# Seven additions of a running total moved from VectorE to accumulating transfers issued by GpSimd

**Trace summary.** The page is one execution under the profiler, slowest core; times in us unless marked ns, Lnnn a source line. Parts: engine busy times, 40 slices in busy tenths (PEclk is TensorE's granted clock), DMA queues, the critical chain, the costliest instruction groups (busy, mean ns, idle before and its releaser), DMA issues.

```text
span 259.3 us, 4734 instructions; the slowest of 8 cores (254.9 to 259.3 us)
## 1 busy us (share of the span) xinstructions
PE 228.5 (88%) x1718; PEld 174.2 (67%) x1718; DVE 192.1 (74%) x491; ACT 160.1 (62%) x279; POOL 32.6 (13%) x66
## 2 busy tenths in 40 slices
PE   6889989999799968898885898999999999779991
PEld 6534323344354947697874797887988888559991
DVE  2798598999998983999775999640495433399975
ACT  2178599777985745586863776634503242559993
POOL 2500600000010041004320024210000000000041
PEclk9999799999999988999999999999899999999999
DMA  6996244000225000000000000000000000000002
GB/s 140 284 312 183 91 152 162 1 3 3 81 83 162 4 0 1 0 3 1 4 0 0 0 3 0 4 0 0 0 3 0 0 3 1 0 0 4 0 3 81
DMA packets 4759, 11.46 MB, mean 44 GB/s; under 512 B 384, under 2 KB 2432, under 8 KB 4608
## 3 DMA queue, kind: packets, MB, share of 16 engines
q1 hardware_dynamic: 4736, 11.16, 14.3%
HBM read 10.63 MB, written 0.52 MB: 43 GB/s over the span
## 4 chain that ended last, share of the span: by engine, by line
PE 36%; DVE 32%; issue 16%; ACT 11%; POOL 2%; DMA 1%; DVEq 0%; ACTq 0%; POOLq 0%; SPq 0%
DVE gat_y L287 9%; PE psum L764 7%; PE psum L1082 5%; DVE gat_t L303 3%; PE psum L1110 3%; PE psum L1105 3%; DVE clip_high L645 3%; ACT att_wt L1167 2%; PE psum L247 2%; DVE att_wt L1279 2%; POOL ln_rstd L137 2%; PE psum L570 2%; DVE ln_stats L116 1%; DMA x<-in_x 1%; PE psum L997 1%
## 5 line engine op out<-in xcount | busy, mean ns | idle before, releaser
L1279 DVE SCALAR_TENSOR_TENSOR att_wt<-att_wt,clip_high 128x1024 f32<-128x1024 f32 x32 | 37.7, 1219 | 5.5 <-ACT att_wt L1167 5.5
L1167 ACT ACTIVATE att_wt<-psum,bounds 128x1024 f32<-128x1024 f32 x32 | 34.0, 1115 | 6.6 <-PE psum L1082 6.4
L473 PE MATMUL psum<-gat_H,gat_prT 128*128 128x128 f32 x256 | 31.9, 278 | 0.1
L450 PE MATMUL psum<-ident,gat_pr 128*128 128x128 f32 x192 | 25.6, 276 | 6.1 <-ACT gat_pr L384 6.1
L473 PEld LDWEIGHTS psum<-gat_H,gat_prT 128*128 128x128 f32 x256 | 29.9, 192 | 0.7 <-ACT gat_prT L391 0.3
L137 POOL TENSOR_TENSOR ln_rstd<-ln_var_eps,minus_half 128x1 f32<-128x1 f32 (+2 forms) x21 | 18.6, 887 | 82.9 <-DVE ln_var_eps L124 82.8
L764 PE MATMUL psum<-fc_H,clip_high 128*128 128x257 f32 x128 | 28.8, 380 | 0.0
L384 ACT ACTIVATE gat_pr<-gat_t,gat_shift 128x1024 f32<-128x1024 f32 x16 | 18.4, 1151 | 15.3 <-DVE gat_shift L307 8.5
L450 PEld LDWEIGHTS psum<-ident,gat_pr 128*128 128x128 f32 x192 | 21.1, 141 | 8.8 <-ACT gat_pr L384 8.6
L764 PEld LDWEIGHTS psum<-fc_H,clip_high 128*128 128x128 f32 x128 | 24.1, 190 | 3.3
L391 ACT ACTIVATE gat_prT<-psum 128x1024 f32<-128x1024 f32 x24 | 24.2, 1009 | 0.0
(11 more groups left out here) (170 smaller groups left out, 406.7 us busy)
## 6 DMA issues: line engine op xcount, KB each, us to landing
adj<-in_adjT SPq DMA_DIRECT2D x8, 512.0 KB, 7.4
adj<-in_adj SPq DMA_DIRECT2D x8, 512.0 KB, 3.4
later<-in_later SPq DMA_DIRECT2D x1, 1421.5 KB, 13.9
x<-in_x SPq DMA_DIRECT2D x2, 256.0 KB, 3.7
out_x<-x SPq DMA_DIRECT2D x4, 128.0 KB, 1.8
first<-in_first SPq DMA_DIRECT2D x1, 257.0 KB, 4.7
```

The source lines that it names most:

```text
L450: last = pe.transpose(self.turned(t)[:, j * P:(j + 1) * P], self.m["pr"][:, t % 3, j * P:(j + 1) * P], self.w["ident"])
L473: last = pe.matmul(self.acc(t), self.m["prT"][:, t % 2, j * P:(j + 1) * P], self.H[:, j, 0:F], start=(j == 0), stop=(j == NT - 1))
L1167: act.activation(self.wt[:, u % WT_RING, 2 * p:2 * p + 2, :], self.scores[:, 2 * p:2 * p + 2, :], ACT.Exp, bias=self.w["minus_clip"][:], s ...
L1279: dve.scalar_tensor_tensor(out=wt, in0=wt, scalar=LOWEST_WEIGHT, in1=high, op0=ALU.max, op1=ALU.min).then_inc(self.wt_made, 1)
```

**Old kernel.**

- Time, median of 3 runs: 260.77 us
- The profiled execution: its time / the span of its slowest core: 261.11 us / 259.3 us
- Spans of the 8 cores: 254.9 to 259.3 us
- Busy: TensorE, VectorE, ScalarE, GpSimd: 228.5, 192.1, 160.1, 32.6 us
- VectorE, the clipping of the weights (L1279), 32 instructions: 37.7 us, 1219 ns each
- Transfers by GpSimd: none

**Computes.**

```python
def _L0_gnn_ref(x, adj_matrix, Wq, bq, Wk, bk, Wv, bv, Wo, bo, gamma, beta):
    ...
    scores = jnp.einsum('bhnd,bhjcd->bhnjc', q, kc) / jnp.sqrt(jnp.asarray(Dh, dtype=q.dtype))
    scores = jnp.clip(scores, -10.0, 10.0)
    mask = adj_matrix.reshape(N, Nc, CHUNK)[None, None]
    scores = jnp.where(mask == 0, jnp.asarray(-10.0, scores.dtype), scores)
    attn = jax.nn.softmax(scores, axis=-1)          # over the 128 keys of one chunk
    ctx = jnp.einsum('bhnjc,bhjcd->bhnd', attn, vc)   # sums over the chunks j too
    ctx = ctx.transpose(0, 2, 1, 3).reshape(B, N, Dout)
    out = ctx @ Wo.T + bo
    out = out + x
    ...
h = jnp.maximum(_layernorm(x, axis=-1), 0.0)
x = x + _L0_gnn_ref(h, adj, ...)
```

**Patch.** The additions whose number is below `ADDS_BY_DMA` = 7, all those of the first half of the queries, leave VectorE. In their place GpSimd issues, one after the other, a transfer from `part` to `total` that adds to its destination, waits for it to land, and then raises `added` by one. GpSimd does this behind its setup work and ahead of the reciprocal roots of the norms. The three additions of the second half's first group stay on VectorE.

```diff
+ADDS_BY_DMA = 7
 ADDS = [7, 10]
...
         self.added = c.sem(f"{tag}_added")
+        self.add_landed = c.sem(f"{tag}_add_landed")
...
     def vector_add(self, dve, g, i):
 
-        if (g, i) in TOTAL_OF:
+        if (g, i) in TOTAL_OF or part_number(g, i) < ADDS_BY_DMA:
             return
         n = part_number(g, i)
         self.wait_used(dve, ("R", g, i))
...
         self.gpsimd_setup(pool)
+        self.gpsimd_adds(pool)
         second, third = (HALF_TILES, NT - LAST), (NT - LAST, NT)
...
+    def gpsimd_adds(self, pool):
+
+
+        for g, (_, units) in enumerate(GROUPS[:2]):
+            for i in range(units):
+                if (g, i) in TOTAL_OF:
+                    continue
+                n = part_number(g, i)
+                self.wait_used(pool, ("R", g, i))
+                pool.dma_start(self.total[:, 0, :], self.part[:, n % PARTS, :],
+                               accum_op=ALU.add).then_inc(self.add_landed, 16)
+                pool.wait_ge(self.add_landed, 16 * (n + 1))
+                pool.sem_inc(self.added, 1)
```

**Effect.** New time over old: 1.027, so slower.

The changed kernel takes 267.75 us (median of 4 runs, 266.92 to 268.34) against 260.86 us before (median of 4 runs, 259.54 to 261.09): a ratio of 1.027, 95% interval 1.023 to 1.032. It is slower by 6.9 us. The forecast was 262.3 us with a range up to 267.5 us.

The account below looks back on a forecast made before the run. VectorE was taken as tightest, TensorE and ScalarE nearly full; TensorE waits in order for seven serial transfers. 260.8 + 1.5 us for the later projection, nothing for VectorE's relief, gave 262.3 us, range 258.4 to 267.5.

Parts of the forecast that it names:

- the start of the chain: First of the seven serial transfers: predicted to start when the first part is made, at 46.1 + 0.68 = 46.8 us.
- the length of its transfers: Each accumulating 256 KB transfer with issue and wait: 3.3 to 4.3 us, likeliest 3.8, seven times before the first half's projection.
- The relief of VectorE: Seven additions, 4.8 us, leave VectorE; TensorE's idle time from 40 to 80 us caps the gain at 2.7 us.
- its faster case: Additions take 3 us or less, chain through by 68 us, relief up to 2.7 us: 258.1 us; over 1% faster, chance 0.15.
- the forecast's own 1.5 us: First half's output projection predicted at 46.8 + 7 x 3.8 = 73.4 us, 1.5 us later than before, with TensorE standing still there.

**Why the prediction was wrong.**

The forecast was slower by 1.5 us, and the kernel became slower by 6.9 us. The direction and the mechanism held: a serial chain that ends after TensorE is ready for the output projection of the first half. Of the sum, two terms were mis-sized, the start of the chain a little and the length of its transfers much, and one term, the clock behind the wait, was missing.

**The main cause.** The seven additions form a serial chain: GpSimd waits for each transfer to land before it issues the next, because all of them add into the same tile. The chain ran from 45.74 to 75.95 us, 30 us for what VectorE did in 4.8 us, and TensorE, which had nothing left ahead of the projection at 70.15 us, stood 5.94 us for it (core 3, as all single figures below). With the chain shortened alone (each transfer a quarter of the size) the kernel took 260.97 us, a ratio of 1.000 to before; with three of the seven additions as transfers 260.63 us; with all seven transfers at full size beside VectorE's additions and nobody waiting for them 261.02 us, against 260.95 us for the kernel before (25 runs). So it is the wait for the chain's end, and not the traffic nor the issuing. The Trainium skill, "DMA: Bandwidth & Descriptors", section "Rules for kernel authors", says that an accumulating transfer reads its destination and writes it later with nothing holding the bytes in between, and that one waits for the earlier one's semaphore. The kernel does so; no run here left the wait out.

**The length of a transfer: right while undisturbed, wrong at the end.** The prediction took 3.8 us for one addition: 2.3 us for a plain transfer of 256 KB, 0.5 to 1.0 us for reading the destination, 0.5 to 1 us for issue and the wait between two. Measured, a plain copy by GpSimd lands in 2.3 us, the addition adds 1.0 us, and 0.53 to 0.6 us pass between a landing and the next issue: a period of 3.85 to 3.9 us. That the sum came so close is partly luck: no row stood behind the last two terms, and the one transfer of 256 KB on the page before, the load of `x` at the start, took 3.7 us and not 2.3.

The term was then used for all seven. The first two periods were 4.2 and 4.1 us, and the last two 5.1 and 5.2 us (landings of 4.56 and 5.05 us; on other cores up to 6.3). The chain took 30.35 us up to the projection in place of 7 x 3.8 = 26.6, which is 3.75 us of the error; 2.8 of them are the last two periods.

Why some transfers land late is not shown. The last two ran beside 512 KB loads of the mask, issued at 66.5 and 70.5 us when ScalarE's mask work lets them go, and every landing above 5.2 us in the changed kernel has such a load beside it; since the kernel before issues its own at 68.4 and 72.4 us, the overlap could have been seen in advance. But on core 1 the last two transfers ran beside the same loads and landed in 3.31 us, and on cores 4 and 6 the second and fourth took 4.1 to 5.2 us with no mask load under way. No run took the loads away.

The same page of the Trainium skill, section "Anatomy of one DMA — SWDGE (gpsimd) path", fits 2.0 us + bytes / 436e3 to a transfer issued by GpSimd, which is an estimated 2.6 us for 256 KB and 2.15 us for 64 KB. The measured 2.3 us of the plain copy of 256 KB lies a little under it, the measured 3.3 us of the adding one above it. The 2.3 to 2.4 us of the adding one of 64 KB lie a little above it too, and bear out that most of a transfer is fixed.

**The clock: missing.** The prediction ended its sum at the wait. Behind the stand the granted clock was 0.50, the level of 1.2 GHz, for about 4 us, and the stretch from the projection to the end of the attention grew from 18.92 to 20.85 us. With 48 transposes put ahead of the wait, five cores had the clock at 1.00 behind it and took 18.9 to 19.0 us for this stretch, so the low clock was worth about 1.9 us on core 3. The kernel's own time did not fall in that run (267.54 us), since on its slowest cores TensorE still stood for 1.0 to 2.3 us behind the transposes, and on most of them the chain was longer. On the core of the changed kernel that stood least, 2.81 us, the loss behind the wait was 1.1 us. The Trainium skill, "TensorE: Matmul & The Clock Gate", "Part 1: The HAM clock gate", says that the engine's clock has two states and falls to half after idling; the traces agree, 0.50 after 5.9 us of standing. A short stand went either way: behind the 48 transposes one core lost the full clock after standing 1.91 us and another kept it after 2.17.

**The relief of VectorE: overrated.** The prediction gave it nothing in its sum and up to 2.7 us in its faster case, which is all the idle time of TensorE from 40 to 80 us. It was not asked what that idle time waited for. One wait ends at VectorE, ahead of the transposes of the second group's reciprocals; the others, 0.39, 0.38, 1.08 and 0.36 us, end at ScalarE (2.7 us in all). Core 3 before and, second, after (start us, us, line, tiles, count, and in brackets how long TensorE stood and for whom):

```profile
55.60 0.63 PE L1028 MATMUL psum<-ident,att_recT 128*128 128x128 f32 x4 [0.50 <-DVE att_recT L1351]
```

```profile
53.68 0.66 PE L1030 MATMUL psum<-ident,att_recT 128*128 128x128 f32 x4
```

The wait of 0.50 us is gone after the change, and those of 0.39, 0.38 and 1.08 us for ScalarE ahead of the projection are unchanged. TensorE began its last work ahead of the projection 25.37 us after the first product in place of 25.91, and with three of the additions as transfers the projection itself came after 25.86 us in place of 26.40: 0.54 us both times, for 4.8 us and 2.1 us of work taken off an engine that was 97% busy from 60 to 80 us. A busy share of 97% said that VectorE had work queued, not that the others waited for it: TensorE started its scores every 3.6 us from 56.2 to 63.4 us before and from 54.3 to 61.5 us after, with its own instructions back to back in both. After the change VectorE simply waits in the freed time (0.79 us for ScalarE's exponentials, 1.56 us for TensorE's transposes). A chain that was fast enough would therefore have given, by this estimate, some 0.5 us, and not the 2.7 us of the forecast's 258.1 us.

**The sum, on core 3 from the first product.** The start of the chain came 0.3 us later than assumed, the chain took 3.75 us more, which with the forecast's own 1.5 us makes 5.56 us; the clock adds 1.93 us. That is 7.5 us for the core that was traced, against 6.9 us for the median of the kernel's time. An undisturbed chain alone would have cost about half: on core 1, with every landing at 3.3 to 3.6 us, the projection came 2.4 us later than before and the clock added 1.1. The range was drawn from transfers of one length and no clock, and closed 0.25 us short of the measured time.

**What to carry to other kernels.**

An operation moved to a transfer trades its duration for a latency, and a running total pays that latency once for each term: multiply the full period (landing plus the turn to the next issue, here 3.9 us for 256 KB) by the number of terms, lengthen those that fall beside other transfers, and compare with the slack of the first in-order wait for the total, before counting what the relieved engine gains. If TensorE then stands for some microseconds, add what it loses at its lower clock behind the stand (here 1.1 us behind 2.8 us and 1.9 us behind 5.9). And count as relief only those waits of the next engine that end at the busy one: here 0.50 of 2.7 us.

**What the runs showed of the hardware that was not expected.**

- An accumulating transfer of 256 KB within SBUF, issued by GpSimd, lands in 3.3 us when nothing else moves, a plain one in 2.3 us; the seven take 4.0% against 1.8% of the 16 engines' span for the same 1.84 MB, in 1008 against 560 packets. An accumulating one of 64 KB lands in 2.3 to 2.4 us.
- GpSimd's own instruction for an accumulating transfer is 0.87 us long, for a plain one 0.55 us, at either size (0.87 to 0.90 us for the quarter); the first one of an execution is 0.3 us longer.
- Raising a semaphore by an instruction of GpSimd's own between two transfers costs 0.3 us of the chain each time: with it the period of an accumulating 256 KB is 3.9 us, in the run with nobody waiting, which leaves it out and otherwise differs in the loop only by the tiles of the transfer, 3.6, at the same landing of 3.3.
- Seven such transfers, 1.84 MB in some 26 us, with nobody waiting for them, slowed the other engines by nothing that shows: the stretch from the first product to the projection stayed at 26.39 to 26.41 us on all cores.
